# A recommendation tower: twelve one-hot tables in pairs, grams moved out of PSUM whole and packed by small DMAs, layers 1 and 2 in native fp32 with samples as columns

### What does this kernel compute?

```python
e = jnp.stack([tbl_0[ids[:, 0]], ..., tbl_25[ids[:, 25]]], axis=1)        # (512, 26, 128)
all_vecs = jnp.concatenate([dense_proj[:, None, :], e], axis=1)           # (512, 27, 128)
interactions = jnp.einsum('bnd,bmd->bnm', all_vecs, all_vecs)
rows, cols = np.triu_indices(27, k=1)
z = jnp.concatenate([dense_proj, interactions[:, rows, cols]], axis=1)
h = jnp.concatenate([z, dense_proj], axis=1)                              # (512, 607)
h = jnp.maximum(h @ W_top1 + b_top1, 0.0)                                 # 512 units
h = jnp.maximum(h @ W_top2 + b_top2, 0.0)                                 # 256 units
y = h @ W_top3                                                            # (512, 1)
```

### Which lines change?

- Twelve tables (all of 1000 rows) are looked up by one-hot products in six pairs, for all four tiles; one DVE instruction makes the one-hot chunk of both tables of a pair (1024 columns instead of 512). 56 gathers are left, 14 a tile.
- The gram of four samples leaves PSUM whole: one copy for each four matmuls (DVE and ACT by turns, three banks) into GT. From there 36 DMAs a batch (18 issued by SP, 18 by ACT) move the diagonal blocks into Z, a dense triangle of three K-tiles. The batches are tiles 0 and 1, tile 2, tile 3. The copies of tiles 2 and 3 wait until the first batch's DMAs have landed.
- Layers 1 and 2 are native fp32 with samples as columns: no splits of Z and W1, no transposes between the layers; layer 1 has four K-tiles (the dense one first). ACT does the ReLU of layer 1, DVE bias and ReLU of layer 2. Layer 3 is a matmul too, and y leaves in rows of 128.

```diff
+QUAD = 4
+NROW = NVEC
 NCOL = NVEC - 1
...
+GROUPS = P // QUAD
+NK = 8
+GK = GROUPS // NK
 CH = 8
...
+HALF = CH // 2
+KT = 3
+DENSE = KT
+RAWS = 3
+WARM = 24
...
+PAIRS = [((0, 1), 0), ((7, 10), 0), ((18, 19), 0), ((20, 21), 0), ((22, 23), 0), ((24, 25), 0)]
+NP = len(PAIRS)
+_HOT = [f for pair, _ in PAIRS for f in pair]
...
+PAIR_BANKS = [(0, 1), (5, 6)]
+ROW_BANKS = [2, 3]
+GRAM_BANKS = [4, 5, 6]
+H1_BANK = 7
+H2_BANK = 0
+BATCHES = [((0, 1), 0, 18), ((2,), 0, 18), ((3,), 1, 18)]
+BATCH_OF = {t: n for n, (tiles, _, _) in enumerate(BATCHES) for t in tiles}
...
+    n = NVEC - 2 * sum(t >= first for _, first in PAIRS)
...
+def blocks():
+    out, at = [], 0
+    for top in range(NCOL, 0, -KT):
+        cols = list(range(max(top - KT + 1, 1), top + 1))
+        out.append((cols, top, at))
+        at += top
+    return out
+BLOCKS = blocks()
+ONES = BLOCKS[-1][2] + BLOCKS[-1][1]
...
     rows = {t: [("rows", t, b) for b in range(len(turns(t)))] for t in range(TILES)}
...
+    after_pair = {0: rows[0][:1], 1: rows[0][1:3], 2: rows[0][3:], 3: rows[1][:2], 4: rows[1][2:3], 5: rows[1][3:]}
+    steps = [("high", 0), ("hot", 0, 0), ("low", 0), ("hot", 0, 1)]
+    for i in range(NP):
+        steps += [("pair", i, 0)]
+        if i + 1 < NP:
+            steps += [("high", i + 1), ("low", i + 1), ("hot", i + 1, 0)]
+        steps += [("pair", i, 1)]
+        if i + 1 < NP:
+            steps += [("hot", i + 1, 1)]
+        steps += after_pair[i][:1] + [("pairout", i)] + after_pair[i][1:]
+    steps += [("add",)]
+    grams = {t: [("gram", t, k) for k in range(NK)] for t in range(TILES)}
+    steps += grams[0][:4] + rows[2][:1] + grams[0][4:]
+    steps += grams[1][:4] + rows[2][1:2] + grams[1][4:] + [("shift", 0)]
+    steps += rows[2][2:] + grams[2] + [("shift", 1)]
+    steps += rows[3][:2] + [("one", 0)] + rows[3][2:3] + [("two", 0), ("one", 1), ("three", 0)] + rows[3][3:]
+    steps += grams[3][:4] + [("two", 1)] + grams[3][4:] + [("shift", 2), ("three", 1)]
+    steps += [("one", 2), ("two", 2), ("three", 2), ("one", 3), ("two", 3), ("three", 3)]
+    return steps
...
+ROW_ENGINE = ["act" if PROGRAM.index(s) < OH_END or n % 2 else "dve" for n, s in enumerate(ROWS)]
...
+        vecs = sb("vecs", [P, 2, turns(0)[-1][-1] + 1, D])
+        XT = sb("XT", [P, TILES, P, NVEC])
+        dT = sb("dT", [P, TILES, QUAD, GROUPS])
+        GT = sb("GT", [P, 2, QUAD * NCOL * GROUPS])
+        Z = [sb(f"Z{n}", [P, QUAD, KT, len(tiles) * GROUPS]) for n, (tiles, _, _) in enumerate(BATCHES)]
...
+        hot_id = sb("hot_id", [P, 2, 2, BATCH], I32)
+        raw = sb("raw", [P, RAWS, CH, D])
+        high = sb("high", [P, 2, 2, CH, D], F32R)
+        low = sb("low", [P, 2, 2, CH, D], F32R)
+        hot = sb("hot", [P, CH, 2, BATCH], F32R)
+        w1_sb = sb("w1_sb", [P, KT + 2, H1])
+        w2_sb = sb("w2_sb", [P, UC, H2])
+        b2_sb = sb("b2_sb", [P, VC])
+        w3_sb = sb("w3_sb", [P, VC, P])
...
+        bank = [ctx.enter_context(nc.psum_tensor(f"bank{i}_ps", [P, 4, P], F32)) for i in range(8)]
...
+        def gt(n):
+            tiles, at, _ = BATCHES[n]
+            flat = GT[:, at, :] if len(tiles) == 1 else GT[:, :, :].rearrange("p a c -> p (a c)")
+            return flat.rearrange("p (c g) -> p c g", c=QUAD * NCOL)
+        def z_of(t, kt):
+            n = BATCH_OF[t]
+            at = BATCHES[n][0].index(t) * GROUPS
+            return Z[n][:, :, kt, at:at + GROUPS]
+        def shift(eng, n, part):
+            tiles, _, by_sp = BATCHES[n]
+            moves = [(j, b) for b in range(len(BLOCKS)) for j in range(QUAD)]
+            eng.wait_ge(pads_set, len(BATCHES))
+            eng.wait_ge(pulled["dve"], NK // 2 * (tiles[-1] + 1))
+            eng.wait_ge(pulled["act"], NK // 2 * (tiles[-1] + 1))
+            for j, b in moves[0::2] if part == 0 else moves[1::2]:
+                cols, rows, at = BLOCKS[b]
+                lo = j * NCOL + cols[0] - 1
+                eng.dma_start(Z[n][at:at + rows, j, 0:len(cols), :],
+                              gt(n)[j * NROW:j * NROW + rows, lo:lo + len(cols), :]).then_inc(z_in[n], 16)
+        z_all = 16 * QUAD * len(BLOCKS)
...
             def load_hot_id(i):
                 if i >= 2:
...
+                    sp.wait_ge(hot_set, CH * (i - 1))
+                sp.dma_start(hot_id[:, i % 2], hot_ids[i].partition_broadcast(P)).then_inc(hot_id_in[i % 2], 16)
+            def load_raw(n):
+                if n >= RAWS:
+                    sp.wait_ge(low_set, n - RAWS + 1)
+                sp.dma_start(raw[:, n % RAWS], hot_tables[n]).then_inc(raw_in[n % RAWS], 16)
...
+            for i in range(1, NP):
+                if i >= 2:
+                    load_hot_id(i)
+                    load_raw(2 * i)
+                load_raw(2 * i + 1)
+            sp.dma_start(w1_sb[:], w1).then_inc(w1_in, 16)
             sp.dma_start(w2_sb[:], w2).then_inc(w2_in, 16)
...
+            sp.dma_start(b2_sb[:], b2).then_inc(w3_in, 16)
+            sp.dma_start(w3_sb[:], w3).then_inc(w3_in, 16)
+            for step in PROGRAM:
+                if step in (("rows", 0, 0), ("rows", 1, 0)):
+                    load_dense(step[1] + 2)
+                if step[0] == "shift":
+                    shift(sp, step[1], 0)
+                if step[0] == "three":
+                    t = step[1]
+                    n = layer_order("three").index(t)
+                    sp.wait_ge(y_ready, n + 1)
+                    sp.dma_start(out[t * P:(t + 1) * P, :].rearrange("b o -> o b"),
+                                 y[0:1, n % 2, :]).then_inc(y_stored[n % 2], 16)
+            for n in range(2):
+                sp.wait_ge(y_stored[n], 16 * TILES // 2)
...
             for t in range(TILES):
                 for b, slots in enumerate(turns(t)):
                     if t >= 2:
...
+                        pool.wait_ge(turned, ROWS.index(("rows", t - 2, b)) + 1)
                     for slot in slots:
                         if slot >= 1:
                             f = SLOT_VEC[slot] - 1
...
                                 bass.IndirectOffsetOnAxis(ap=idx[:, t, f:f + 1], axis=0),
                             ).then_inc(gathered[t][b], 16)
...
+        def empty_rows(eng, name, copy, t, b):
+            n = ROWS.index(("rows", t, b))
+            if ROW_ENGINE[n] != name:
                 return
...
+            slots = turns(t)[b]
+            ps = bank[ROW_BANKS[n % 2]]
             eng.wait_ge(turned, n + 1)
...
+            if b == 0:
+                copy(dT[:, t], ps[:, 0, :].rearrange("p (g j) -> p j g", j=QUAD)).then_inc(dense_set, 1)
+            copy(XT[:, t, :, slots[0]:slots[-1] + 1],
+                 ps[:, 0:len(slots), :].rearrange("p f b -> p b f")).then_inc(taken[name], 1)
+        def empty_gram(eng, name, copy, t, k):
+            q = NK * t + k
+            if chunk_done(q)[0] != name:
+                return
+            n = BATCH_OF[t]
+            at = BATCHES[n][0].index(t) * GROUPS + GK * k
+            if t >= 2:
+                eng.wait_ge(z_in[0], z_all)
+            eng.wait_ge(grams, q + 1)
+            copy(gt(n)[0:QUAD * NROW, :, at:at + GK].rearrange("p c g -> p g c"),
+                 bank[GRAM_BANKS[q % 3]][0:QUAD * NROW, :, 0:QUAD * NCOL]).then_inc(pulled[name], 1)
...
+            def hot_half(i, h):
+                first = PAIRS[i][1]
+                if h == 0:
+                    dve.wait_ge(hot_id_in[i % 2], 16 * (i // 2 + 1))
+                for c in range(HALF * h, HALF * (h + 1)):
+                    if i >= 1:
+                        dve.wait_ge(hot_used, CH * (i - 1) + c + 1)
+                    dve.tensor_scalar(hot[:, c, :, first * P:], hot_id[:, i % 2, :, first * P:], row[:, c:c + 1],
+                                      None, ALU.is_equal).then_inc(hot_set, 1)
+            def low_part(i):
+                for s in range(2):
+                    n = 2 * i + s
+                    dve.wait_ge(high_set, n + 1)
+                    dve.tensor_tensor(low[:, i % 2, s], raw[:, n % RAWS], high[:, i % 2, s].bitcast(F32),
+                                      ALU.subtract).then_inc(low_set, 1)
+            def relu_two(t):
+                n = layer_order("two").index(t)
+                dve.wait_ge(h2_summed, n + 1)
+                if n == 0:
+                    dve.wait_ge(w3_in, 32)
+                if n >= 1:
+                    dve.wait_ge(y_summed, n)
+                for c in range(VC):
+                    dve.tensor_scalar(h2T[:, c, :], bank[H2_BANK][:, c, :], b2_sb[:, c:c + 1], 0.0,
+                                      ALU.add, ALU.max).then_inc(h2_ready, 1)
+            def take_y(t):
+                n = layer_order("three").index(t)
+                dve.wait_ge(y_summed, n + 1)
+                if n >= 2:
+                    dve.wait_ge(y_stored[n % 2], 16 * (n // 2))
+                copy(y[0:1, n % 2, :].rearrange("p (g j) -> p j g", j=QUAD),
```

(227 more changed lines are left out.)

236 lines of the change are left out of this document (9 added, 227 removed).

### What does the profiler show before the change?

The page is one execution under the profiler, slowest core; times in us unless marked ns, Lnnn a source line. Parts: engine busy times, 40 slices in busy tenths (PEclk is TensorE's granted clock), DMA queues, the critical chain, the costliest instruction groups (busy, mean ns, idle before and its releaser), DMA issues.

```text
span 147.5 us, 1965 instructions
## 1 busy us (share of the span) xinstructions
PE 113.5 (77%) x649; PEld 97.7 (66%) x649; DVE 87.0 (59%) x242; ACT 70.4 (48%) x190; POOL 84.9 (58%) x84
## 2 busy tenths in 40 slices
PE   5969739996298977499997995499799996889600
PEld 5958537684286966379997774489777796778400
DVE  6589696699940899290479931017993259940300
ACT  3053531767043799902379921127992349932000
POOL 2587887888987777777777777777774000000000
PEclk9999986999658999969999999559999999999995
DMA  3938999679611222222222125421222000000000
GB/s 84 332 114 274 280 396 385 197 237 254 223 36 50 59 56 58 53 53 53 53 53 57 54 51 47 52 52 50 52 58 54 0 0 2 4 0 0 0 0 0
DMA packets 6938, 14.14 MB, mean 96 GB/s; under 512 B 2368, under 2 KB 3136, under 8 KB 6928
## 3 DMA queue, kind: packets, MB, share of 16 engines
q1 hardware_dynamic: 4176, 8.18, 16.9%
q0 software_dynamic: 2464, 5.05, 14.4%
q10 hardware_dynamic: 288, 0.79, 1.8%
HBM read 14.01 MB, written 0.00 MB: 95 GB/s over the span
## 4 chain that ended last, share of the span: by engine, by line
POOL 46%; issue 14%; ACT 14%; PE 13%; DMA 6%; DVE 1%; DVEq 0%
POOL vecs L279 46%; ACT Z L412 11%; PE gram_ps L505 3%; DMA vecs<-tbl,idx 3%; DMA idx<-ids 3%; ACT Zh L412 3%; PE h_ps L523 2%; PE h_ps L527 2%; PE h_ps L524 2%; PE turn_ps L487 1%; PE gram_ps L550 1%; PE gram_ps L527 1%; PE gram_ps L524 1%; PE gram_ps L523 1%; ACT XT L412 0%
## 5 line engine op out<-in xcount | busy, mean ns | idle before, releaser
L279 POOL DMA_INDIRECT vecs<-tbl,idx x77 | 84.1, 1092 | 26.8 <-issue 22.6
L412 ACT ACTIVATE Z<-gram_ps 32x48 f32<-32x48 f32 (+1 forms) x128 | 32.7, 255 | 7.8 <-PE gram_ps L505 6.2
L307 DVE COPY Z<-gram_ps 32x48 f32<-32x48 f32 (+1 forms) x128 | 31.0, 242 | 8.9 <-PE gram_ps L505 7.1
L505 PE MATMUL gram_ps<-XT 128*128 128x104 f32 x256 | 32.2, 282 | 5.1 <-ACT Z L412 4.0
L505 PEld LDWEIGHTS gram_ps<-XT 128*128 128x128 f32 x256 | 30.6, 198 | 6.9 <-issue 4.0
L412 ACT ACTIVATE XT<-turn_ps 128x512 f32<-128x512 f32 (+1 forms) x23 | 16.4, 713 | 30.4 <-PE turn_ps L487 15.4
L352 DVE TENSOR_SCALAR hot<-hot_id,row 128x512 fp32r<-128x512 int32 (+1 forms) x56 | 23.1, 478 | 4.1 <-DMA hot_id<-hot_ids 2.6
L475 PE MATMUL turn_ps<-hot,high 128*128 128x512 f32 (+1 forms) x56 | 23.1, 433 | 1.3 <-ACT high L412 1.3
L487 PE MATMUL turn_ps<-ident,vecs 128*128 128x128 f32 x81 | 14.0, 304 | 12.1 <-DMA vecs<-tbl,idx 12.0
L475 PE MATMUL turn_ps<-hot,low 128*128 128x512 f32 (+1 forms) x56 | 22.1, 415 | 0.0
L487 PEld LDWEIGHTS turn_ps<-ident,vecs 128*128 128x128 f32 x81 | 10.5, 156 | 14.9 <-issue 13.8
(11 more groups left out here) (51 smaller groups left out, 91.1 us busy)
## 6 DMA issues: line engine op xcount, KB each, us to landing
raw<-hot_tables SPq DMA_DIRECT2D x6, 512.0 KB, 5.7
w_raw<-w SPq DMA_DIRECT2D x4, 512.0 KB, 7.3
hot_id<-hot_ids SPq DMA_DIRECT2D x6, 256.0 KB, 5.3
vecs<-tbl,idx POOLq DMA_INDIRECT x77, 2.6
raw<-hot_tables ACTq DMA_DIRECT2D x1, 512.0 KB, 7.2
w_sb<-w SPq DMA_DIRECT2D x1, 512.0 KB, 5.5
hot_id<-hot_ids ACTq DMA_DIRECT2D x1, 256.0 KB, 5.0
vecs<-dense SPq DMA_DIRECT2D x4, 64.0 KB, 5.5
```

Source lines behind the costliest of these rows:

```text
L279: pool.indirect_dma_start(vecs[:, t % 2, slot, :], None, tables[f], bass.IndirectOffsetOnAxis(ap=idx[:, t, f:f + 1], axis=0),).then_inc(ga ...
L307: last = copy(Z[32 * mq:32 * mq + 32, 0:n, 4 * GB * k + j:4 * GB * (k + 1):4].rearrange("p m g -> p g m"), gram_ps[k % 2][32 * j:32 * j + ...
L412: return nc.scalar.activation(o, i, ACT.Copy)
L505: mm = nc.tensor.matmul(gram_ps[k % 2][:, g, 0:QUADS * NCOL], XT[:, t, s:s + QUADS, :].rearrange("p b s -> p (b s)"), XT[:, t, s:s + QUADS ...
```

### What were the times without the change?

| | before |
|---|---|
| time, median of 3 executions | 149.18 us (148.6 to 151.73) |
| span of the profiled execution | 147.5 us |
| PE busy | 113.5 us (77%) |
| DVE busy | 87.0 us (59%) |
| ACT busy | 70.4 us (48%) |
| POOL busy | 84.9 us (58%) |
| mean granted PE clock, share of full | 0.919 |
| chain that ended last | POOL 46%, issue 14%, ACT 14%, PE 13%, DMA 6% |

### Faster or slower?

The kernel became slower: 168.35 us (median of 4, 168.12 to 169.6) against 149.2, a ratio of 1.13 (95% interval 1.1227 to 1.1373). The forecast was 152 us, with a range to 166.

What follows compares the result with a forecast made beforehand. Gathers no longer bind; one chain on DVE, PE and DMA queues does: one-hot to 64 us, grams to 81, then shifts, grams and layers to 147, last store 4: span 151, time 152 us, range 140 to 166.

Steps and rivals of the forecast that it cites:

- the price of an issue: Moves from GT to Z: a DMA issue takes 0.45 us of its queue, so 18 on each queue are 8 us.
- later start of the first batch: Before the first moves: grams of tiles 0 and 1, with tile 2's transposes, end near 81 us, when shift 0 begins.
- landing: After each batch's issues: landing adds some 3 us; tile 2's copies wait for all of shift 0, 81 to 92 us.
- the last store: End of the kernel: the store of y, 7.1 us before, now goes in a row and should take about 4.
- The mechanism: Around the moves: serial issue and waits spend what the gathers gave back; ACT cannot empty rows or do ReLUs while issuing.
- The gathers: On POOL: 56 left of 77, at the same pace, end near 83 us instead of 120 and no longer bind.
- the one-hot stage: On DVE: 48 matrices at about 0.7 us, 12 low parts at 1.2, 48 us in all, ending near 64 us.
- The grams: On PE: 7.6 us a tile at PE's own pace, since one copy per four matmuls replaces sixteen per eight.
- The forecast's way to the other side: Strongest case for a faster kernel: short DMAs issue in half the time, each shift gives 4 us back, end at 139 us.

### Why was the prediction wrong?

The forecast was 152 us and the kernel takes 168.35. Point by point:

- **The main cause of the slowdown is the issuing of the 108 small DMAs from GT to Z.** With all of them left out, and the waits for them, the kernel takes 125.3 us. They cost 43 us, while everything else in the change (12 one-hot tables, 21 gathers fewer, whole gram copies, native fp32 layers without splits and turns) gains about 24 us on the 149.2 us of before. The net is the measured loss of 19. That it is the issuing, and not the carrying, two runs show: a third of the bytes in each move left the time at 168.9 us, and exactly 16 rows in each move, which took 0.13 us off each of the 54 issues of a queue (7.0 us), brought it to 161.5 us, 7.4 less than that.
- **The step that failed is one term: the price of an issue.** The forecast took 0.45 us for each of the 18 moves that a queue issues in a batch, from the spacing of loads that fill all 128 partitions, hence 8 us a batch. Measured were 0.72 us (SP) and 0.75 us (ACT) in the median, and 13.7 to 14.7 us a batch on ACT. Three batches of about 14.1 in place of 8.1 us are 18 us too little in the sum. 168.35 less 18 is 150, near the forecast's 152, but that nearness is in part luck: below, the sum also lacks some 6 us of slow clock, and has about 8 us too many (3 by its later start of the first batch, 3 for landing, 2.5 for the last store).
- **The mechanism was told rightly in the main.** The forecast said that the moves are serial, that ACT can neither empty rows nor do ReLUs while it issues, and that PE waits for it. The waits show it: PE stood 15.6 us for rows that ACT had to empty, and 11.2 and 11.9 us for layer 1's ReLU, 38.7 us in three stretches. One wait was another than forecast: behind the first batch the gram copies of tile 2 were to wait for its landing, 3 us after the last issue. No landing ended a wait on the chain; ACT was emptying rows 0.05 us after that issue (the line at 92.82 us below).
- **The gathers and the one-hot stage came near the forecast.** The gathers end near 80 us (forecast 83), at their own pace. The one-hot products end at 59.2 us (forecast 64). DVE's matrices took 0.69 us each with 1024 columns (33.0/48, counted as the forecast did), where 0.7 was worked out from the shapes with 384 and 512. The forecast added the stage up from DVE's 48 us (measured 47.1), but PE paced it on the chain, at 7.3 us a pair and 0.3 to 0.9 for turned rows, with DVE close behind; the forecast had not worked out PE's share.
- **The grams came a little better than forecast**: those of tiles 0 and 1 took 14.0 us on the chain (4.90, 6.07 and 3.05), with turned rows between, against 7.6 us a tile in the forecast. But ACT's emptying of the last turned vectors, 2.6 us before the first gram, was not in the sum. The first batch began at 78 us instead of 81, early by the one-hot stage and not by the grams.
- **The last store was cheaper than the forecast.** It was put at 4 us, from 7.1 us for a column of 128 separate elements; as one row it took at most 1.5 us (from 164.97 us, the start of its issue, to the end of the span, 166.5).
- **What the forecast left out is the clock.** While PE stands idle behind a batch the granted clock falls, to 0.51 of the full 2.4 GHz from 110 to 120 us, that is close to its lower level, 1.2 GHz. The first work after each wait is slower for it. The table's line for that stretch, then the chain of the changed kernel behind the three batches (L453 is the gram, L481 layer 2, L491 layer 3, L466 layer 1):

```profile
110.00:120.00 10.00, 2.66 (x12) 2.69 (x13) 0.00 (x0) 1.13 (x2) 0.00 (x0) 0.51 0.03 6
```

```profile
92.82 0.56 ACT XT L364
...
93.46 7.75 PE bank_ps L453 x64
...
117.34 3.49 PE bank_ps L481 x16
...
149.86 3.77 PE bank_ps L481 x16
...
154.31 1.23 PE bank_ps L491 x4
155.54 4.80 PE bank_ps L466 x32
...
161.10 2.04 PE bank_ps L481 x16
```

The chain of the kernel without the moves has the same work at a granted clock of 1.00 (there L447, L475, L485 and L460):

```profile
78.84 6.29 PE bank_ps L447 x64
...
90.36 2.02 PE bank_ps L475 x16
...
110.33 2.04 PE bank_ps L475 x16
...
113.06 0.71 PE bank_ps L485 x4
113.77 3.59 PE bank_ps L460 x32
```

The differences are 1.5 us behind each of the first two batches and 3.5 us behind the third, 6.4 us in all. With them the 43 us come out, by an estimate from the rows: the three batches hold the chain for 42.7 us on ACT's queue, PE does 6.9 us of its work meanwhile (0.00, 3.88 and 2.99), and 6.4 us are the slow clock, together 42.2.

- **Two explanations of the dear issues fell.** The queues do not slow each other much: with all 36 moves on SP an issue still took 0.68 us, a batch 25.9 us and the kernel 181.9 us. The bytes do not matter: with a third of them in each move an issue took 0.73 us and the kernel 168.9 us. Which number of rows a move has matters in part: with exactly 16 rows in each move (and a third of the bytes) an issue took about 0.60 us and the kernel 161.5 us. Why that is still more than the 0.43 us of a load over 128 partitions is open. The moves go from SBUF to SBUF, the loads from HBM, and no run varied that; reading SBUF is not dear by itself, since the last store of y, from SBUF to HBM, issued in 0.22 us (the one right behind a batch took 0.57).

The forecast's way to the other side, an issue at half the price and an end at 139 us, pointed the wrong way for the price. It was right that this one price decides: the kernel took 125 us without the moves, 162 with cheaper issues, 168 as it is, and 182 with all of them on one queue.

### What carries over to other kernels?

A stage that moves data by many small DMAs cost here the number of DMAs on one queue times the issue of one, and a third of the bytes changed nothing. Take that issue from a DMA of the same shape, with the same number of rows and between the same memories, or allow for more: here it was 0.72 to 0.75 us, where big loads took 0.43. Look also at what the issuing engine owes to the others while it issues: here PE's grams and layers stood behind it three times, the work after each wait met a lowered clock, and a faster remainder (24 us) was lost almost twice over. Leaving a suspected stage out whole is a good first experiment, since it splits a change of many parts into what it gains and what it loses.

### What did the runs show of the hardware that was not expected?

The issue time of a move goes with the number of its rows, but not with how large that number is. The chain of the kernel with all moves on SP shows single issues (start, us), of which these are the fourth of each four moves with 26, 23, 20, 17 and 14 rows:

```profile
81.16 0.74 SPq L200
...
83.83 0.56 SPq L200
...
86.75 0.72 SPq L200
...
89.39 0.56 SPq L200
...
92.45 0.76 SPq L200
```

23 and 17 rows issue in 0.56 us, 26, 20 and 14 in 0.72 to 0.76; 11, 8, 5 and 2 rows took 0.73, 0.62, 0.67 and 0.57. The pattern is the same with a third of the bytes. So 23 rows cost what 2 rows cost. The Trainium skill's page "DMA: Bandwidth & Descriptors", section "Why a DMA increments its semaphore by 16 and not by 1", says that a DMA is split over the largest number of engines, up to 16, that divides its slowest dimension. The trace agrees. The packets on ACT's own queue, in the changed kernel and in the one with all moves on SP:

```profile
q10 hardware_dynamic: 1434, 1.44, 2.6%
```

```profile
q10 hardware_dynamic: 288, 1.05, 1.6%
```

ACT's 54 moves were 1146 packets, then: 756 rows and 390 more. The engines that this rule gives the nine row counts (13, 1, 10, 1, 14, 11, 8, 5 and 2, in all 65) make 390 over six moves of each. Put in the order of these engines the issue goes up from 0.56 us (one engine, 23 or 17 rows) over 0.57 (two) and 0.67 (five) to 0.72 to 0.76 (ten to fourteen), with eight, 0.62, and sixteen, 0.59 on SP and 0.61 on ACT, lying lower. That the number of engines sets the price is read off these numbers and was not tried; why eight and sixteen lie lower, and why a load over 128 partitions issues in 0.43 us, is open.

In the changed kernel ACT's first move took 1.67 us, its later ones 0.60 to 0.90.
